# Keys of the last two chunks replaced by scores of (q WK) x^T, and the staging of proj respread, in an attention and feed-forward kernel on eight cores

### Which function is being tuned?

```python
# x: (2, 4096, 2048); HS, NH, NG = 128, 16, 4; R = 4
Q = x @ WQ.T + bQ                    # (b, t, 2048)
K = (x @ WK.T + bK)                  # (b, t, 512), tiled R times to 2048
V = (x @ WV.T + bV)                  # the same
scores = jnp.einsum('btd,bsd->bts', Q, K)          # one head over all 2048
scores = jnp.where(causal[None], -jnp.inf, scores)
attn = softmax(scores) / sqrt(128)
x = layernorm(x + (attn @ V) @ proj)
g = (x @ gate_w.T) * gate_s
u = (x @ up_w.T) * up_s
out = layernorm(x + (silu(g) * u) @ down_w.T * down_s)
```

### Which lines change?

- Chunks 6 and 7 get no keys. `query_keys` multiplies the queries of tiles 6 and 7 by WK (a second copy of it in another layout, 4 MB of float32, loaded into the place of the first), and their scores against these chunks are taken from x itself, in 16 matmuls of depth 128 instead of four. The term of the key bias is made in eight small matmuls and added as the scores leave PSUM.
- The values of chunks 6 and 7, the queries' tiles and the low attention tiles are woven in a new order. Chunk 6 is loaded once fold 14 of WQ is done.
- The 16 folds of proj are placed one at a time between them. Only two of the three staging buffers are loaded again, and the projections wait for their own columns alone.
- Chunk 0 comes in six pieces of each tensor instead of seven; for each piece all keys come first, then all values. Chunk 1 does its keys four depths at a time.
- The third of four projection groups of a low tile runs ahead of the values. Bank 7 is no longer used for transposes once the high tiles are done. The first feed-forward weights are loaded behind the scores of tile 6.

```diff
-    KV = [80, 88, 96, 104, 112, 120, 24, 16]
-    kT = [sb("kT%d" % j, [4, 512], BF16, KV[j]) for j in range(NT)]
-    vv = [sb("vv%d" % j, [4, 512], BF16, KV[j] + 4) for j in range(NT)]
+
+    kT = [sb("kT%d" % j, [4, 512], BF16, 80 + 8 * j) for j in range(HI)]
+    vv = [sb("vv%d" % j, [4, 512], BF16, kb) for j, kb in enumerate((84, 92, 100, 108, 116, 124, 16, 20))]
+    wkn = sb("wkn", [4, D], BF16, 0)
+    qw = sb("qw", [CT, 256], BF16, 24)
...
-    LSC = [sb("lsc0", [4, 512], F32, 32), sb("lsc1", [3, 512], F32, 40)]
+    LSC = sb("lsc", [4, 512], F32, 24)
     LPP = [sb("lpp0", [4, 512], BF16, 184), sb("lpp1", [3, 512], BF16, 188)]
-    LZN = sb("lzn", [512], BF16, 46)
+    LZN = sb("lzn", [512], BF16, 191)
...
-    cuts0 = [0, 1, 2, 4, 8, 12, 14, 16]
+    cuts0 = [0, 2, 4, 8, 12, 14, 16]
     for p, (lo, hi) in enumerate(zip(cuts0, cuts0[1:])):
...
         load_piece(wv, wvd, lo, hi, "wv%d" % p, t_wv)
-    load_x(1, [t_wk[12]])
+    load_x(1, [t_wk[14]])
...
         n_pj += 1
-        g, c = i // 4, i % 4
+        g, c = i % 4, i // 4
         stage(prd[g, c], t_pj, i, pjs[:, g, c * 512:(c + 1) * 512], b)
...
-            if n_pj < 16 and not (b == 2 and n_pj >= 9):
+            if n_pj < 16 and b < 2:
                 stage_pj(b)
...
         for ct in range(CT):
-            tm = mm_v(j, sv, ct, bk, [t_wv[ct], bf[bk] if ct == 0 else None], ct == CT - 1)
+            tm = mm_v(j, sv, ct, bk, [t_wv[ct], t_x[j][ct], bf[bk] if ct == 0 else None], ct == CT - 1)
         evac_v(j, sv, bk, tm)
...
     def k_outer(j):
-        for ct in range(CT):
+        for lo in range(0, CT, 4):
             for dq in range(4):
-                tm = mm_k(j, dq, ct, dq, [t_x[j][ct], bf[dq] if ct == 0 else None], ct == CT - 1)
-                if ct == CT - 1:
+                for ct in range(lo, lo + 4):
+                    tm = mm_k(j, dq, ct, dq, [t_x[j][ct], bf[dq] if ct == 0 else None], ct == CT - 1)
+                if lo + 4 == CT:
                     evac_k(j, dq, dq, tm)
...
     def kv_first():
-        for ct in range(CT):
-            last = ct == CT - 1
+        for lo, hi in zip(cuts0, cuts0[1:]):
             for dq in range(4):
-                tm = mm_k(0, dq, ct, dq, [t_wk[ct], t_x[0][ct]], last)
-                if last:
+                for ct in range(lo, hi):
+                    tm = mm_k(0, dq, ct, dq, [t_wk[ct], t_x[0][ct]], ct == CT - 1)
+                if hi == CT:
                     evac_k(0, dq, dq, tm)
             for sv in range(4):
-                tm = mm_v(0, sv, ct, 4 + sv, [t_wv[ct]], last)
-                if last:
+                for ct in range(lo, hi):
+                    tm = mm_v(0, sv, ct, 4 + sv, [t_wv[ct]], ct == CT - 1)
+                if hi == CT:
                     evac_v(0, sv, 4 + sv, tm)
...
     stage_wq(2)
-    for j in range(1, 7):
-        load_x(j + 1, [t_kv[j - 1], t_own[j - 1]])
+    t_wkn = None
+    for j in range(1, HI):
+        if j < 5:
+            load_x(j + 1, [t_kv[j - 1], t_own[j - 1]])
         if j == 1:
...
                 k_group(j, dq, dq)
-                if j == 6 and dq == 0:
-                    q_turn(5, 6)
-                    q_tile(4, 4)
-        if j == 6:
-            folds_pj(2)
+        tk = t_kT[j][3]
         for sv in range(4):
             v_group(j, sv, 4 + sv)
-            if j == 6 and sv == 1:
-                q_turn(4, 7)
-        if j <= 5:
-            own_copy(j)
+        own_copy(j)
         if j == 1:
...
         if j == 5:
-            folds_pj(3)
+            load_x(6, [t_kv[4], t_own[4], t_wq[14]])
+            load_x(7, [t_kv[5], t_own[5]])
+            t_wkn = [P.dma("gpsimd", lambda e, h=h: e.dma_start(
+                out=wkn[:, 2 * h:2 * h + 2, :], in_=wknd[:, 2 * h:2 * h + 2, :]), "wkn%d" % h, [tk])
+                for h in range(2)]
             q_batch()
             q_tile(5, 5)
-            folds_pj(3)
-        if j == 6:
-            folds_pj(2)
...
     t_nm = [None] * NT
+    t_last_sc = [None] * NT
+    t_qw = t_qb = None
+    t_qw2 = []
+
+    def query_keys():
+
+        nonlocal t_qw, t_qb
+        t1 = P.ve(lambda e: e.tensor_copy(bkh[:, :, 0], bkc[:]), [t_c["bkc"]])
+        t_bkh = P.ve(lambda e: e.tensor_sub(bkh[:, :, 1], bkc[:], bkh[:, :, 0]), [t1])
+        for i in (6, 7):
+            for g in range(4):
+                tm = P.pe(lambda e, i=i, g=g: e.matmul(
+                    bank[6][:, 2 * (i - HI):2 * (i - HI) + 2], qT[:, g, i * 128:(i + 1) * 128],
+                    bkh[:, g, :], start=(g == 0), stop=(g == 3)),
+                    [bf[6], t_bkh, t_qT[6], t_qT[7]] if i == 6 and g == 0 else (), i == 7 and g == 3)
+        t_qb = bf[6] = P.ve(lambda e: e.tensor_reduce(
+            qb[:], bank[6][:, 0:4].rearrange("p (i h) -> p i h", i=2), axis=AX.X, op=OP.add), [tm])
+        for h in range(8):
+            bk = (0, 1, 7)[h % 3]
+            for d in (2 * h, 2 * h + 1):
+                for g in range(4):
+                    tm = P.pe(lambda e, d=d, g=g, bk=bk: e.matmul(
+                        bank[bk][:, (d % 2) * 256:(d % 2 + 1) * 256],
+                        wkn[:, g, d * 128:(d + 1) * 128], qT[:, g, HI * 128:NQ],
+                        start=(g == 0), stop=(g == 3)),
+                        [bf[bk], *t_wkn, t_qT[6], t_qT[7]] if d % 2 == 0 and g == 0 else (),
+                        d % 2 == 1 and g == 3)
+            dst = qw[:, 2 * h:2 * h + 2, :].rearrange("p d t -> p (d t)")
+            if h % 2 == 0:
+                t_a = bf[bk] = P.se(lambda e, dst=dst, bk=bk: e.activation(
+                    out=dst, in_=bank[bk][:], func=AF.Copy), [tm, t_sc["l"]])
+            else:
+                t_b = bf[bk] = P.ve(lambda e, dst=dst, bk=bk: e.tensor_copy(dst, bank[bk][:]),
+                                    [tm, t_sc["l"]])
+        t_qw = t_a
+        t_qw2.append(t_b)
     t_z = [None] * NT
...
     def sc_of(i):
-        return (USC, "u") if i > 3 else (LSC[(3 - i) % 2], (3 - i) % 2)
+        return (USC, "u") if i > 3 else (LSC, "l")
...
             ns += 1
-            for dq in range(4):
-                tm = P.pe(lambda e, c=c, dq=dq, bk=bk: e.matmul(
-                    bank[bk][:], qT[:, dq, i * 128:(i + 1) * 128], kT[c][:, dq, :],
-                    start=(dq == 0), stop=(dq == 3 and c < i)),
-                    [bf[bk], t_qT[i], t_kT[c][3]] if dq == 0 else (), dq == 3 and c < i)
+            if c < HI:
+                for dq in range(4):
+                    tm = P.pe(lambda e, c=c, dq=dq, bk=bk: e.matmul(
+                        bank[bk][:], qT[:, dq, i * 128:(i + 1) * 128], kT[c][:, dq, :],
+                        start=(dq == 0), stop=(dq == 3 and c < i)),
+                        [bf[bk], t_qT[i], t_kT[c][3]] if dq == 0 else (), dq == 3 and c < i)
+            else:
+                for ct in range(CT):
+                    tm = P.pe(lambda e, c=c, ct=ct, bk=bk: e.matmul(
+                        bank[bk][:], qw[:, ct, (i - HI) * 128:(i - HI + 1) * 128], xch[c % 2][:, ct, :],
+                        start=(ct == 0), stop=(ct == CT - 1 and c < i)),
+                        [bf[bk], t_qw, *t_qw2, t_x[c][15]] if ct == 0 else (), ct == CT - 1 and c < i)
             if c == i:
...
             tv = bf[bk] = P.ve(lambda e, c=c, bk=bk: e.tensor_scalar(
-                out=buf[:, i - c, :], in0=bank[bk][:], scalar1=1.0, scalar2=None,
-                op0=OP.mult, op1=OP.max, accum_out=mx[:, b, c:c + 1]), [tm, t_sc.get(key)])
+                out=buf[:, i - c, :], in0=bank[bk][:],
+                scalar1=qb[:, i - HI:i - HI + 1] if c >= HI else 0.0, scalar2=None,
+                op0=OP.add, op1=OP.max, accum_out=mx[:, b, c:c + 1]),
+                [tm, t_sc.get(key), t_qb if c >= HI else None])
         tn = P.ve(lambda e: e.tensor_reduce(
...
         t_nm[i] = tn
+        t_last_sc[i] = tm
...
                 start=(d == 0), stop=(d == 3)),
-                [bf[pb], t_zTr[i], t_pj[15]] if d == 0 else (), d == 3)
+                [bf[pb], t_zTr[i], t_pj[4 * c + 3]] if d == 0 else (), d == 3)
         ty = bf[pb] = P.ve(lambda e: e.scalar_tensor_tensor(
...
-    q_tile(6, 1)
-    k_group(7, 0, 0)
-    q_turn(6, 5)
+    v_group(6, 0, 0)
+    q_turn(5, 5)
+    folds_pj(1)
     scores(3)
     softmax(3)
-    folds_pj(2)
-    k_group(7, 1, 1)
-    k_group(7, 2, 0)
+    folds_pj(1)
+    q_tile(4, 1)
+    folds_pj(1)
+    v_group(6, 1, 0)
+    folds_pj(1)
     values(3)
...
     folds_pj(1)
+    q_turn(4, 5)
+    v_group(6, 2, 1)
+    folds_pj(1)
     turn_z(3)
-    k_group(7, 3, 1)
-    q_tile(7, 0)
+    v_group(6, 3, 0)
+    folds_pj(1)
     values(2)
...
     folds_pj(1)
+    q_tile(6, 1)
+    folds_pj(1)
     turn_z(2)
-    q_turn(7, 5)
-    v_group(7, 0, 1)
+    v_group(7, 0, 0)
+    folds_pj(1)
+    q_turn(6, 5)
     values(1)
+    q_tile(7, 1)
+    folds_pj(1)
     scores(0)
...
     folds_pj(1)
+    q_turn(7, 5)
     v_group(7, 2, 1)
-    load_xq(0)
-    load_xq(1)
+    folds_pj(1)
     values(0)
...
     turn_z(0)
+    query_keys()
+    folds_pj(2)
```

(21 more changed lines are left out.)

### What did one profiled run look like?

The page is one execution under the profiler, slowest core; times in us unless marked ns, Lnnn a source line. Parts: engine busy times, 40 slices in busy tenths (PEclk is TensorE's granted clock), DMA queues, the critical chain, the costliest instruction groups (busy, mean ns, idle before and its releaser), DMA issues.

```text
span 1328.6 us, 14881 instructions; the slowest of 8 cores (1321.1 to 1328.6 us)
## 1 busy us (share of the span) xinstructions
PE 1287.4 (97%) x6120; PEld 585.0 (44%) x6120; DVE 333.8 (25%) x528; ACT 169.2 (13%) x251; POOL 74.8 (6%) x143
## 2 busy tenths in 40 slices
PE   5899999998989999999999999999999999999996
PEld 1344444443444444444444444444444444444443
DVE  0023344455768111011110111111110031040435
ACT  0110001223545201111011110111100000000000
POOL 3100010000000000000100000000000000000000
PEclk9999999999999999999999999999999999999999
DMA  9999999429356374555885445454513557465654
GB/s 139 148 200 228 235 241 278 146 80 188 130 183 167 71 120 64 85 88 81 136 147 89 72 75 85 64 89 70 77 19 95 80 79 137 73 147 79 103 147 171
DMA packets 34467, 162.93 MB, mean 123 GB/s; under 512 B 4064, under 2 KB 4960, under 8 KB 21344
## 3 DMA queue, kind: packets, MB, share of 16 engines
q0 software_dynamic: 20016, 92.28, 45.6%
q1 hardware_dynamic: 14384, 69.69, 15.8%
HBM read 237.46 MB, written 16.78 MB: 191 GB/s over the span
## 4 chain that ended last, share of the span: by engine, by line
PE 90%; DMA 3%; DVE 2%; issue 2%; ACT 2%; POOL 1%; DVEq 0%; ACTq 0%; POOLq 0%
PE pb L645 44%; PE pb L803 23%; PE pb L301 7%; PE pb L296 7%; DMA wv<-wvd 3%; PE pb L470 2%; PE pb L528 2%; PE pb L363 1%; PE pb L345 1%; DVE y L574 1%; ACT upp L493 0%; PE pb L507 0%; PE pb L570 0%; DVE st L578 0%; ACT pt L511 0%
## 5 line engine op out<-in xcount | busy, mean ns | idle before, releaser
L645 PE MATMUL pb<-x1T,gu 128*128 128x512 bf16 x2816 | 609.1, 379 | 0.0
L645 PEld LDWEIGHTS pb<-x1T,gu 128*128 128x128 bf16 x2816 | 275.3, 98 | 331.1
L803 PE MATMUL pb<-dT,hT 128*128 128x512 bf16 x1408 | 304.2, 379 | 0.4 <-DVE hT L663 0.4
L803 PEld LDWEIGHTS pb<-dT,hT 128*128 128x128 bf16 x1408 | 137.7, 98 | 166.8 <-issue 0.9
L663 DVE SCALAR_TENSOR_TENSOR hT<-pb,usc,sil 128x512 bf16<-128x512 f32 x88 | 66.1, 751 | 516.1 <-PE pb L645 516.1
L296 PE MATMUL pb<-xch,wk 128*128 128x512 bf16 x512 | 120.4, 390 | 11.7 <-DMA xch<-xT 10.3
L657 ACT ACTIVATE sil<-pb,gsc 128x512 f32<-128x512 f32 x88 | 60.5, 687 | 513.0 <-PE pb L645 512.9
L301 PE MATMUL pb<-wv,xch 128*128 128x512 bf16 x512 | 119.2, 389 | 6.8 <-DMA wv<-wvd 6.8
L296 PEld LDWEIGHTS pb<-xch,wk 128*128 128x128 bf16 x512 | 50.6, 100 | 77.1 <-issue 21.2
L301 PEld LDWEIGHTS pb<-wv,xch 128*128 128x128 bf16 x512 | 50.7, 100 | 70.9 <-issue 14.6
L824 DVE SCALAR_TENSOR_TENSOR y<-pb,dsb 128x512 f32<-128x512 f32 x32 | 22.0, 691 | 217.9 <-PE pb L803 217.6
(11 more groups left out here) (75 smaller groups left out, 400.3 us busy)
## 6 DMA issues: line engine op xcount, KB each, us to landing
gu<-gud POOLq DMA_DIRECT2D x46, 1024.0 KB, 10.5
dT<-dnd POOLq DMA_DIRECT2D x44, 512.0 KB, 6.0
stg<-wqd SPq DMA_DIRECT2D x16, 1024.0 KB, 18.1
stg<-prd SPq DMA_DIRECT2D x16, 1024.0 KB, 9.6
xch<-xT POOLq DMA_DIRECT2D x30, 512.0 KB, 17.8
y<-xq SPq DMA_DIRECT2D x8, 1024.0 KB, 6.8
x1fd<-y SPq DMA_DIRECT2D x8, 1024.0 KB, 4.1
x1r<-x1fd SPq DMA_DIRECT2D x4, 2048.0 KB, 15.3
```

Source lines behind the costliest of these rows:

```text
L645: tm = P.pe(lambda e, ct=ct: e.matmul(bank[bk][:], gu[s][:, w, ct, :], x1T[tch][:, ct, :], start=(ct == 0), stop=(ct == CT - 1)), [tg, bf[ ...
L803: return P.pe(lambda e: e.matmul(bank[tt][:], hT[tt // 4][:, it, (tt % 4) * 128:(tt % 4 + 1) * 128], dT[s % 8][:, it % 4, :], start=(it == ...
```

### How fast was the old version?

| | |
|---|---|
| time before, median of 3 runs | 1329.71 us (1328.95 to 1331.02) |
| the profiled execution's own time | 1330.11 us |
| its span, slowest core | 1328.6 us (all cores: 1321.1 to 1328.6) |
| TensorE matmul busy | 1287.4 us, 97% of the span |
| VectorE / ScalarE busy | 333.8 / 169.2 us |
| feed-forward matmuls (L645 and L803) | 609.1 + 304.2 us busy |
| key projection (L296) / value projection (L301) | 120.4 / 119.2 us busy |
| scores (L470) / values (L528) / projection (L570) | 35.5 / 35.0 / 32.4 us busy |
| DMA: converting queue / plain queue | 92.28 MB, 45.6% / 69.69 MB, 15.8% of 16 engines' span |

### What happened to the run time?

The kernel now needs 1.2% less time.

| | before | after |
|---|---|---|
| median | 1329.71 us (1328.95 to 1331.02) | 1313.73 us (1312.65 to 1315.21) |
| ratio to before, 95% interval | 1 | 0.9879 [0.986, 0.9899] |
| profiled execution, slowest core's span | 1328.6 us (core 2) | 1311.4 us (core 6) |
| spans of the eight cores | 1321.1 to 1328.6 us | 1304.0 to 1311.4 us |

The kernel is faster by 1.2% (1.0 to 1.4%), about 16 us; 13 us had been forecast. In some executions the cores of one die had a lower granted clock and took longer (one of the kernel before took 1579.81 us): these are left out of every time and ratio here.

The account below looks back on a forecast made before the run. TensorE was taken to bound the kernel up to about 430 us. Net work 11.4 + 3.5 + 0.5 - 2.5 = 13 us off 1329.7 gave 1316.7; predicted 1316.5 us, range 1310 to 1324.

Parts of the forecast that it names:

- Removed work: Key projection of chunks 6 and 7 on TensorE: eight groups of 3.45 us left out, 27.6 us saved.
- The product of the queries with WK: New TensorE work: 64 matmuls of 256 columns at half the time of 512, 6.9 us added.
- Its bias and last copy: At the product of the queries with WK: its bias and the wait for its last copy, about 1.5 us added.
- Deeper scores: Three score blocks of 16 instead of 4 matmuls: 36 more at 0.216 us, 7.8 us added.
- Third projection group ahead of the values, and the freed bank: TensorE's waits for exponentials and for a bank shared with transposes: 3 to 4 us given back, summed as 3.5.
- Late fold loads: Folds of proj after 213 us: late loads hold VectorE's evacuations, then TensorE; 2 to 3 us lost, summed as 2.5.
- The start: Chunk 0, keys first: 1 to 2 us off its tail, but chunk 1's first keys wait for data; 0.5 us gained.

Follow-up runs that it names:

- the keys part alone: The changed kernel with the start, the third projection group and bank 7 put back as before; 1322.0 us, ratio 0.9959 to the kernel before.
- the other part alone: The kernel before with only the new start, the third projection group ahead of the values and bank 7 freed; 1322.86 us, ratio 0.9959.

### Why was the prediction right, and where it was off?

The main cause: TensorE bounds the stretch in which the keys of chunks 6 and 7 were made, so the 128 matmuls left out were worth their full 27.6 us; with 128 matmuls of that size put back, the kernel took 1341.5 us instead of 1313.7, 27.8 us more. What replaces them costs two thirds of that. The rest of the gain comes from the side changes, the start and the third projection group with the freed bank: in the kernel before they alone gave 5.4 us. Below, a stretch is the time between two instructions that all the kernels have, on one core.

- Removed work, counted as 27.6 us at 0.216 us a matmul: right, as above. The Trainium skill, "TensorE: Matmul & The Clock Gate", section "Back-to-back issue gap", gives a gap of 216 ns for 512 columns at the full clock, for matmuls by themselves, and 131 ns in a long stream of weight loads and matmuls. The trace agrees with the first, though this is such a stream (10.36 us for 48), and not with the second.
- The product of the queries with WK, counted as 6.9 us: 7.14 us by the timeline. The gap formula in the same section of the Trainium skill gives 109 ns for 256 columns, so an estimate of 7.0 us for 64; the trace has 112 ns each.
- Its bias and last copy, counted as 1.5 us: too small. On core 6 TensorE waited 1.34 us for the bias' rounding on VectorE and 1.16 us for the last copy, and the eight small matmuls took 0.25, together 2.75 us.
- Deeper scores, counted as 7.8 us: 7.2 us by the stretch of the high tiles (86.1 to 93.3 us with the old order of projections). With 12 of the 16 matmuls of each of the three blocks left out, only 4.2 us came back, since two folds of proj stand in VectorE's order at that place and the deep blocks had hidden them (a new wait of 2.43 us).
- Third projection group ahead of the values, and the freed bank, counted as 3.5 us: the size is right. With these and the start alone in the kernel before, the stretch of the high tiles went from 86.1 to 82.5 us and what follows from 936.1 to 935.5. The way there was not quite the one counted on. The bank's wait of 2.1 us went, but the 3.4 us of waits for exponentials came back as 3.1 us of waits for VectorE. And on four of the eight cores the wait for the bank had a price that was not counted: the eight matmuls behind it took up to 3.42 us instead of 1.89 (387.82 us, core 2), at a granted clock of 0.55. No run separates the group from the bank.
- Late fold loads, counted as 2.5 us lost on the thought that they hold VectorE's evacuations: wrong as to what costs. With 13 of the 16 loads left out the kernel was no faster (1314.6 us against 1313.7, ratios 0.9893 and 0.9879 of before). The stretch from the queries' batch to the scores of tile 7 had only its outliers removed (92.5 to 92.7 us on all cores instead of 92.6 to 95.3): the mechanism exists, on single cores that were not the slowest here. What did cost on every core was a fold whose data were there, ahead of the copies of tile 3's scores: 1.3 us. The net of the keys part, 16.0 us out of one stretch and 7.2 into the next, is 8.8 us; the forecast had 11.4 (the work removed less the work added), less 2.5 for late loads, which is 8.9: that was luck, since 2.5 us too much for late loads stood against 1.3 us too little for the bias and the last copy and 1.3 us for the fold, which was not counted.
- The start, counted as 0.5 us: this is the step that was mis-sized, and with it the sum of 13 instead of 16. The argument was that DMA is full there, so that TensorE only waits elsewhere. In the two profiles the values of chunk 1 began 3.4 us earlier in the middle of the cores and 1.4 us earlier on the latest; with the old start put back alone the ratio went from 0.9879 to 0.9927, 6.4 us. In the middle of the cores TensorE is done with chunk 0 at 50.4 us instead of 54.2, and there the 3.4 us arise; which of the start's edits brings them, no run separates. The shift of the waits that the forecast named does happen. Before, the first keys of chunk 1 waited four times for the copies of chunk 0's keys, 1.36 us in all on every core. After, six cores wait 0.6 to 3.8 us there for chunk 1's own data instead, and two wait once for a copy (0.92 and 0.97 us). TensorE of before, core 2 (two of the four waits), and after, core 6:

```profile
56.14 0.38 PE L296 MATMUL pb<-xch,wk 128*128 128x512 bf16 x1 [0.76 <-ACT kT L287]
56.72 0.38 PE L296 MATMUL pb<-xch,wk 128*128 128x512 bf16 x1 [0.20 <-ACT kT L287]
```

```profile
54.85 3.61 PE L302 MATMUL pb<-xch,wk 128*128 128x512 bf16 x16 [1.15 <-DMA xch<-xT]
59.29 10.52 PE L302 MATMUL pb<-xch,wk 128*128 128x512 bf16 x47 [0.82 <-DMA xch<-xT]
```

How much of the start reaches the slowest core stays open: the time up to the values of chunk 1 differs by 4 to 9 us between the cores of one run (61.6 to 69.7 us in the kernel after), and three ways to size it give 1.2 us (what start, third group and bank alone gained beyond the two later stretches), 3.4 and 6.4 us. The slowest cores of the two kernels that differ in the start alone took 69.9 and 69.7 us for it, so the 6.4 us are not shown to lie there. Nor do the parts add up: the keys part alone gained 5.4 us (3.6 to 7.3) and the other part alone 5.4 (3.6 to 7.4), together 10.8 of the 16.1. No run shows where the remaining 5 us come from. In the middle of the cores the stretch from the queries' batch to the scores of tile 7 lost 15.2 us with the keys part alone, nearly the 16.0 of both parts, but three of its cores took 95.5 to 97.2 us there where the others took 92.5 to 94.0, and its last stretch took 936.8 us against 935.2; that accounts for some of it.

### What carries over to other kernels?

Where the windows show TensorE busy throughout, a matmul left out is worth its hand-over time in full (here 27.2 to 27.4 us by the stretch, 27.6 by the count); the errors lie in the small waits around the new work and in the parts taken for minor. Ask of each helper on an in-order engine (a fold, a rounding) what stands behind it, whether its data are late or not. Cut the program at instructions that both kernels have and compare the stretches core by core: stretches that repeat to 0.1 us settle what total times with a spread of 3 us can't.

### What was unexpected of the hardware?

A short wait of TensorE could cost about as much again behind it. On core 2 of the kernel after, it waited 1.44 us for VectorE and was busy for 2.74 of 5.20 us; the 64 matmuls with 256 columns that follow took 8.62 us instead of 7.15, with the granted clock at 0.50 for about 3 us of them and at 1.00 from 277 us on. On core 0 with the keys part alone the wait was 1.85 us and the product took 9.99 us. Over six kernels and eight cores, 11 of 48 products were slower (8.53 us and more). The one wait doesn't tell them apart: 1.54 us was followed by 7.15 us on core 6 of the keys part alone, and 0.55 us by 8.81 us on core 0 with the old start. None of the 16 cores of the two kernels without that wait (the later fold loads left out, 128 matmuls more) had a slow product. The kernel before has the same thing behind its 2.09 us wait for a bank, on four of eight cores with the same wait.

DMA fell idle where the start was meant to be bound by it. After the change the load of chunk 1 waits for the last piece of WK instead of the one before it, and is issued at 47.90 instead of 38.59 us on core 6; the DMA share from 45 to 50 us was 0.32 there, against 1.05 before, in the windows of core 6 after and then before that follow. On every core after, one of the windows 40 to 45 and 45 to 50 us has a share of 0.32 to 0.72; before, none is under 0.96.

```profile
45.00:50.00 5.00, 4.95 (x15) 1.94 (x17) 0.00 (x0) 0.00 (x0) 2.10 (x4) 0.66 0.32 59
```

```profile
45.00:50.00 5.00, 4.43 (x21) 1.87 (x20) 0.00 (x0) 0.10 (x1) 0.00 (x0) 1.00 1.05 181
```
